# Delta rule on eight cores: three decay buffers instead of two, keys of the next head group projected among the joins, level scales begun in the chunk loop, norms by products with ones

### What does this kernel compute?

```python
q = _short_conv(hidden_states @ Wq, conv_q).reshape(B, T, H, DK)   # 4 taps, then silu
k = _short_conv(hidden_states @ Wk, conv_k).reshape(B, T, H, DK)
v = _short_conv(hidden_states @ Wv, conv_v).reshape(B, T, H, DV)
q = _l2norm(q) * SCALE
k = _l2norm(k)                      # x * rsqrt(sum(x * x) + 1e-6)
g_grouped = (hidden_states @ Wf1 @ Wf2).reshape(B, T, H, NG)       # NG = 8
g_eff = -jnp.exp(A_log)[:, None] * jax.nn.softplus(g_grouped + dt_bias.reshape(H, NG))
beta = jax.nn.sigmoid(hidden_states @ Wb)

def step(S, inp):
    qt, kt, vt, gt, bt = inp
    S = S * jnp.exp(gt)[..., None]
    err = jnp.einsum('bhk,bhkv->bhv', kt, S)
    delta = bt[..., None] * (vt - err)
    S = S + kt[..., None] * delta[:, :, None, :]
    ot = jnp.einsum('bhk,bhkv->bhv', qt, S)
    return (S, ot)
gate = (hidden_states @ Wg + bg).reshape(B, T, H, DV)
y = o * jax.nn.silu(gate)
y = y * jax.lax.rsqrt(jnp.mean(y * y, -1, keepdims=True) + EPS) * norm_w
return y.reshape(B, T, H * DV) @ Wo
```

### Which lines change?

Three buffers hold the decay tables, and the tables 0 to 2 of the next group are loaded during the present one. The suffix decays no longer go through DRAM and POOL: they are transposed once on PE, and DVE multiplies the transposed keys by them. Norms come from ACT's squares and products with a column of ones, instead of transposes with squares summed on ACT. Values are scaled on ACT, not DVE; the diagonal of Aqk is spread on ACT, and R (which now also serves as Qd) is cleared in part on ACT instead of whole on POOL. Level scales 0 and 1 of the next group's keys are put between the chunk steps on POOL. The projections of the next group are moved: 0 ahead of the elimination, 1 to 3 in it, 4 to 6 among the joins, 7 to 11 in the chunk loop (before: 0 to 3 in the elimination, 4 to 10 in the chunk loop, 11 ahead of the next group's norms). Level 0's pair product reads unscaled keys directly.

```diff
-    NL = LEVELS + 2
+    NL = LEVELS + 1
...
+    DECS = 3
+    GATES = (1, 0, 2, 3)
...
-        dec = nc.alloc_sbuf_tensor_at("dec", [P, 2, WIDE], F32, offset=gw.slab + 4 * (4 * KC * SLOTS * DH + 3 * WIDE))
+        dec = nc.alloc_sbuf_tensor_at("dec", [P, DECS, WIDE], F32, offset=gw.slab + 4 * (4 * KC * SLOTS * DH + 3 * WIDE))
...
-        Qd = sb("Qd", [P, CELLS, P])
...
         Tm = sb("Tm", [P, CELLS, HALF])
         R = sb("R", [P, CELLS, P])
...
+            def load_decay(grp, k):
+                j = dec_of(grp, k)
+                if k >= DECS:
+                    sp.wait_ge(scaled, NL * grp + k - DECS + 1)
+                    sp.wait_ge(q_scaled, LEVELS * grp + k - DECS + 1)
+                elif grp:
+                    sp.wait_ge(scaled, NL * grp + k - DECS + 1)
+                    if k == DECS - 1:
+                        sp.wait_ge(q_last, grp)
+                    else:
+                        sp.wait_ge(q_scaled, LEVELS * (grp - 1) + k - DECS + 1 + NL)
+                for b in range(SLOTS):
+                    head = SLOTS * grp + b
+                    src = decay_dram[k][head * NG:(head + 1) * NG, :].unsqueeze(0).broadcast_to([P // NG, NG, T])
+                    sp.dma_start(dec[:, j, b * T:(b + 1) * T], src).then_inc(dec_loaded[j], 16)
...
+                    load_values_weights(1)
+                load_decay(grp, 4)
+                load_decay(grp, 5)
+                load_decay(grp, 6)
                 if grp:
...
+                load_decay(grp, 7)
...
+                    gw.load_k(sp, grp + 1)
+                    gw.load_q(sp, grp + 1)
+                    load_decay(grp + 1, 0)
+                    load_decay(grp + 1, 1)
                     sp.wait_ge(gate_added, TPB * (grp + 1))
                     gw.load_gate(sp, grp + 1)
+                    load_decay(grp + 1, 2)
+                if grp + 2 < GROUPS:
+                    load_values_weights(grp + 2)
 
             groups(body)
...
+                d = dec[:, dec_of(grp, k), :]
+                pool.wait_ge(dec_loaded[dec_of(grp, k)], loads_of(grp, k))
+                if k == 0:
+                    if grp:
+                        pool.wait_ge(*QU.full(("far", grp - 1, SLOTS - 1)))
+                    for h in range(SLOTS):
+                        v = slice(h * T, (h + 1) * T)
+                        pool.wait_ge(silu_done, PRE * grp + SLOTS + h + 1)
+                        last = nc.gpsimd.tensor_tensor(up(KQ[0][:, 0, v], 1), up(KT[:, v], 1), up(d[:, v], 1),
...
+            def scale_next(c, grp):
+
+                pool.wait_ge(*DU.full(("o", grp - 1, c)))
+                pool.wait_ge(dec_loaded[dec_of(grp, 1)], loads_of(grp, 1))
+                last = nc.gpsimd.tensor_tensor(of_chunk(KQ[1][:, 0, :], c), of_chunk(KT[:, :], c),
+                                               of_chunk(dec[:, dec_of(grp, 1), :], c), ALU.mult)
+                if c == TPB - 1:
+                    last.then_inc(scaled, 1)
 
...
             def norms(which, grp):
 
-                pool.wait_ge(squared, 2 * SLOTS * grp + SLOTS * (which + 1))
+                pool.wait_ge(stat_taken, 2 * grp + which + 1)
                 v = slice(which * CELLS, (which + 1) * CELLS)
-                then(nc.gpsimd.tensor_scalar(ss[:, v], sq[:, v], 1e-6, None, ALU.add))
...
             def body(grp, more):
-                norms(0, grp)
-                if grp == 0:
-                    scale(1, grp)
-                for k in range(2, LEVELS):
+                for k in range(2, LEVELS + 1):
                     scale(k, grp)
-                if grp:
-                    pool.wait_ge(*TU.full(("u", grp - 1, TPB - 1)))
-                    nc.gpsimd.memset(R[:, :, :], 0.0).then_inc(R_cleared, 1)
...
-                    scale_y(c, grp)
-                    if more and c >= TPB - 2:
-                        pool.wait_ge(silu_done, PRE * (grp + 1) + 2 * SLOTS)
-                        scale(c - (TPB - 2), grp + 1)
+                scale_y(0, grp)
+                if more:
+                    scale(0, grp + 1)
+                    scale_next(0, grp + 1)
+                    scale_next(1, grp + 1)
+                scale_y(1, grp)
+                if more:
+                    scale_next(2, grp + 1)
+                scale_y(2, grp)
+                if more:
+                    norms(0, grp + 1)
+                    scale_next(3, grp + 1)
+                scale_y(3, grp)
...
+            def squares(grp, m):
+                which, b = divmod(m, SLOTS)
+                act.wait_ge(silu_done, PRE * grp + SLOTS * (1 + which) + b + 1)
+                if m >= 2:
+                    act.wait_ge(*sums_read(grp, m - 2))
+                elif grp:
+                    act.wait_ge(*sums_read(grp - 1, 2 * SLOTS - 2 + m))
+                nc.scalar.activation(squares_of[m % 2], (KT, QT)[which][:, b * T:(b + 1) * T], ACT.Square
+                                     ).then_inc(squared, 1)
+
...
+                def clear_joined():
+
+                    act.wait_ge(*TU.full(("u", grp - 1, TPB - 1)))
+                    zeros = Bc[SMALL - 1][:, :, 0:NEAR // 2].unsqueeze(2)
+                    for rows_, cols in ((near(0), near(1)), (near(2), near(3)), (LOWER, UPPER)):
+                        part = R[rows_, :, cols].rearrange("p i (a n) -> p i a n", n=NEAR // 2)
+                        last = nc.scalar.activation(part, zeros[rows_].broadcast_to(list(part.shape)), ACT.Copy)
+                    last.then_inc(R_cleared, 1)
+
+                def take_values(b):
+
+                    x = ("vt", grp, b)
+                    act.wait_ge(*PU.full(x))
+                    act.wait_ge(norm_ready, 2 * grp + 1)
+                    for i in range(4):
+                        t = 4 * b + i
+                        last = nc.scalar.activation(bv[:, t, :], PU.tile(x)[:, i * P:(i + 1) * P], ACT.Copy,
+                                                    scale=brk[:, t:t + 1])
+                    last.then_inc(bv_ready, 1)
...
+                act.wait_ge(diag_ready, grp + 2)
+                act.wait_ge(pairs_ready, SMALL * (grp + 1))
+                for j in range(NEARS):
+                    last = nc.scalar.activation(Aqk[near(j), :, near(j)], Aqc[near(j), :, :], ACT.Copy)
+                last.then_inc(aqk_spread, 1)
                 if more:
-                    silu(SLOTS - 1, grp + 1)
-                take_keys(2)
-                take_keys(3)
...
                     nc.scalar.activation(R[LOWER, EIGHT * h:EIGHT * (h + 1), UPPER], cells(bankT[LOWER, :], HALF),
                                          ACT.Copy, scale=-1.0).then_inc(r_whole, 1)
-
...
+                if more:
+                    tap(6, grp + 1)
+                    silu(5, grp + 1)
...
+            def norm(grp, m):
+
+                which, b = divmod(m, SLOTS)
+                units, x = sum_units(which), ("norm", grp, which)
+                pe.wait_ge(squared, 2 * SLOTS * grp + m + 1)
+                if b == 0:
+                    pe.wait_ge(*units.free(x))
+                for i in range(4):
+                    t = 4 * b + i
+                    last = mm(units.tile(x)[:, t:t + 1], squares_of[m % 2][:, i * P:(i + 1) * P], ones[:, 0:1])
+                last.then_inc(units.written if b == SLOTS - 1 else summed, 1)
+
+            for m in range(SLOTS):
...
-                            last = mm(out.rearrange("p (w n s) -> p w n s", w=2, s=s), kq[:, 0, :],
+                            last = mm(out.rearrange("p (w n s) -> p w n s", w=2, s=s),
+                                      kq[:, 0, :] if l else KT[:, tokens(t, j)],
                                       kq.rearrange("p w (n two s) -> p w n two s", two=2, s=s)[:, :, :, 1, :])
...
-                        last = nc.tensor.transpose(PU.tile(x)[:, i * P:(i + 1) * P], dec[:, 0, t * P:(t + 1) * P],
+                        last = nc.tensor.transpose(PU.tile(x)[:, i * P:(i + 1) * P], KT[:, t * P:(t + 1) * P],
                                                    ident[:, :])
...
+                gates(1, 0)
+                gates(1, 1)
                 if grp:
-                    project(PRE - 1, grp)
-                pe.wait_ge(g_loaded, 32 * (grp + 1))
-                norm(0)
-                norm(1)
+                    y_out(grp - 1, TPB - 2)
+                turn_keys(0)
                 gates(0, 0)
                 gates(0, 1)
-                norm(2)
+                level(0)
+                turn_keys(1)
                 if grp:
-                    y_out(grp - 1, TPB - 2)
                     y_turn(grp - 1, TPB - 1)
-                gates(1, 0)
-                gates(1, 1)
-                norm(3)
+                norm(grp, 4)
+                norm(grp, 5)
+                level(1)
+                turn_keys(2)
                 if grp:
                     y_out(grp - 1, TPB - 1)
-                level(0)
-                norm(4)
-                level(1)
-                norm(5)
-                norm(6)
-                for b in range(2, TPB):
```

(196 more changed lines are left out.)

270 lines of the change are left out of this document (119 added, 151 removed).

### What does the profiler show before the change?

The page is one execution under the profiler, slowest core; times in us unless marked ns, Lnnn a source line. Parts: engine busy times, 40 slices in busy tenths (PEclk is TensorE's granted clock), DMA queues, the critical chain, the costliest instruction groups (busy, mean ns, idle before and its releaser), DMA issues. The chain is left out here.

```text
span 1021.6 us, 22945 instructions; the slowest of 8 cores (996.2 to 1021.6 us)
## 1 busy us (share of the span) xinstructions
PE 850.6 (83%) x9259; PEld 620.3 (61%) x9259; DVE 551.7 (54%) x1248; ACT 436.6 (43%) x1194; POOL 386.1 (38%) x343
## 2 busy tenths in 40 slices
PE   6665888977989779898788797766998999997998
PEld 4224766646766567775677654444556566665887
DVE  4856664756847668377762232357884333333411
ACT  2553463634735337345461341126883333333211
POOL 0548470577704877038871210156601000000122
PEclk9797897978979879699885978987999999999899
DMA  5166903058130581303618014125820006000361
GB/s 130 63 152 148 203 19 83 0 150 211 48 83 2 146 212 50 83 1 105 169 43 334 1 29 147 57 56 122 252 79 1 1 15 249 1 1 1 108 213 40
DMA packets 57049, 97.24 MB, mean 95 GB/s; under 512 B 8112, under 2 KB 24272, under 8 KB 56784
## 3 DMA queue, kind: packets, MB, share of 16 engines
q1 hardware_dynamic: 56288, 94.46, 33.1%
q0 software_dynamic: 384, 1.05, 0.4%
q10 hardware_dynamic: 272, 0.26, 0.1%
HBM read 89.58 MB, written 7.62 MB: 95 GB/s over the span
## 5 line engine op out<-in xcount | busy, mean ns | idle before, releaser
L677 POOL TENSOR_TENSOR KQ<-KT,dec 128x512 f32<-128x512 f32 x128 | 180.7, 1443 | 33.4 <-DMA dec<-decay 28.6
L938 PE MATMUL bankP<-XT,W 128*128 128x512 f32 x192 | 102.6, 662 | 18.4 <-DVE VT L1310 8.5
L824 ACT ACTIVATE Qd<-Rc 32x256 f32<-32x256 f32 x160 | 66.0, 412 | 60.0 <-DVE Rc L1453 58.2
L938 PE MATMUL bankQ<-KQ 128*32 128x32 f32 (+2 forms) x2944 | 56.8, 214 | 41.7 <-issue 28.1
L2079 POOL TENSOR_TENSOR e_sg<-e_sg,e_share 128x256 f32<-128x256 f32 x16 | 11.5, 725 | 201.8 <-ACT e_sg L2066 199.3
L938 PEld LDWEIGHTS bankQ<-KQ 128*32 128x32 f32 (+1 forms) x2944 | 50.6, 124 | 55.6 <-issue 38.2
L718 POOL TENSOR_TENSOR yrs<-yms,mhalf 128x4 f32<-128x4 f32 x16 | 16.2, 1014 | 157.4 <-DVE yms L1331 157.4
L938 PEld LDWEIGHTS bankP<-XT,W 128*128 128x128 f32 x192 | 36.3, 210 | 59.1 <-issue 32.4
L1380 DVE TENSOR_TENSOR KQ<-QT,dec 128x1024 f32<-128x1024 f32 x28 | 40.9, 1462 | 40.2 <-DMA dec<-decay 36.1
L2716 ACT ACTIVATE c_s<-c_s,c_nmax 128x512 f32<-128x512 f32 x64 | 45.9, 717 | 23.5 <-DVE c_nmax L2794 23.5
L2019 PE MATMUL e_bank_up<-XT_hid,e_gu 128*128 128x256 f32 (+1 forms) x216 | 50.7, 393 | 0.3 <-DMA e_dn<-in_L_ffn_down 0.3
(11 more groups left out here) (343 smaller groups left out, 2063.5 us busy)
## 6 DMA issues: line engine op xcount, KB each, us to landing
dec<-decay SPq DMA_DIRECT2D x144, 256.0 KB, 5.7
s_all<-in_L_ffn_all SPq DMA_DIRECT2D x9, 768.0 KB, 10.4
e_gu<-in_L_ffn_gate_up SPq DMA_DIRECT2D x9, 736.0 KB, 7.9
l_W<-in_L_ffn_kv_wT SPq DMA_DIRECT2D x8, 512.0 KB, 8.0
e_dn<-in_L_ffn_down SPq DMA_DIRECT2D x9, 384.0 KB, 8.6
decay<-KQ SPq DMA_DIRECT2D x9, 256.0 KB, 2.1
W<-in_L_attn_Wv SPq DMA_DIRECT2D x4, 512.0 KB, 7.8
W<-in_L_attn_Wk SPq DMA_DIRECT2D x4, 512.0 KB, 7.2
```

The lines of the kernel that those rows point to most:

```text
L677: last = nc.gpsimd.tensor_tensor(out[:, v], a[:, v], b[:, v], ALU.mult)
L824: last = nc.scalar.activation(Qd[near(j), eight(h), near(j)], Rc[near(j), eight(h), :], ACT.Copy)
L938: return nc.tensor.matmul(out, lhsT, rhs, start=first, stop=last)
```

### What were the times without the change?

| | before |
|---|---|
| median of 3 runs | 1024.59 us (1021.58 to 1026.03) |
| the profiled execution | 1023.4 us, of its slowest core the span is 1021.6 us |
| spans of the eight cores | 996.2 to 1021.6 us |
| busy, PE / PE weight load | 850.6 us (83%) / 620.3 us (61%) |
| busy, DVE / ACT / POOL | 551.7 us (54%) / 436.6 us (43%) / 386.1 us (38%) |
| scales on POOL (128x512, 128 of them) | 180.7 us busy, 33.4 us idle before, of it 28.6 us for the decay DMA |
| query scales on DVE (128x1024, 28 of them) | 40.9 us busy, 40.2 us idle before, of it 36.1 us for the decay DMA |
| decay loads | 144 issues of 256 KB, median 5.7 us from issue to landing |

### What was predicted before the run?

Waits for decay tables, then GpSimd's key scales, were taken as the bound up to the elimination. Gains of 11 to 12, 2 and 5 us against 8 lost gave about 10 us in each of four groups: 1024.6 - 38 = 987 us (966 to 1010).

### What happened to the run time?

Run time went up by 4.4%.

| | before | after |
|---|---|---|
| median of 10 runs | 1022.4 us (1016.2 to 1026.0) | 1065.9 us (1060.5 to 1071.8) |
| ratio, 95% interval | | 1.0439 (1.0404 to 1.0473) |
| profiled execution, span of its slowest core | 1023.4, 1021.6 us | 1068.6, 1066.8 us |
| mean of the eight spans, mean granted clock | 1008.5 us, 0.898 | 1055.5 us, 0.877 |
| busy on the slowest core, PE / DVE / ACT / POOL | 850.6 / 551.7 / 436.6 / 386.1 us | 890.5 / 550.8 / 444.1 / 343.4 us |

What follows compares the result with a forecast made beforehand.

Steps and rivals of the forecast that it cites:

- TensorE is not the limit up to the elimination: First 45.5 us of a group's period: the scaling engines wait for decay tables (VectorE 5.98 us), then GpSimd's key scales pace.
- Level 0 is 6 us earlier, the elimination at about 231: Second group's levels: level 2 scaled at about 212, elimination at about 231 instead of 242.81, 11 to 12 us saved.
- Three projections out of the chunk loop, +5 us: Chunk loop: three projections move into waits of the joins, booked as 5 us gained a group.
- The sums by ones cost 2 us a group: Chunk loop: the sums by ones come into it, a loss of 2 us, within the -8 us booked together.
- The wait for U in each chunk step: Chunk loop: this wait is no longer filled with a projection, an estimated loss of 1 us a step.
- The last value convolution: Ahead of the inverse: this convolution, 2.31 us at 274.77, leaves the path, another 2 us gained.
- The way to be slower that was named: Levels stay bound by GpSimd and ACT's added work; 3 us more a group, about 1037 us; chance of slower 0.05.
- the earlier start: Levels: third buffer and early loads remove the wait for tables; elimination comes 11 to 12 us earlier in a group.

### Why was the prediction wrong?

The forecast was 987 us (966 to 1010); 1065.9 us was measured, and the sign was wrong.

**The main cause.** The new order of instructions on TensorE makes it wait where the old one hardly did. Twelve projections of the next group (products that make its keys, values and queries) are worked in between, each followed by a convolution on VectorE. In each of three chunk loops the last of them, projection 11, now waits 3.7 us for the convolution of projection 10, which VectorE does only in the same chunk step; in the old order the waits of projections for a convolution there were 1.4 and 0.3 us. In each group the last value transposes wait for ScalarE's scaling of the values (13.9 us in the four groups, mean over cores, against 5.0 us when VectorE did it in the old order), and the products of level 4, which are ready, stand behind them. Behind the first of these waits TensorE went on at the lower of its two clocks: projection 11 then took 3.78 us instead of 1.88, at a granted clock of 0.50 where it had been 1.00. Of the second, the levels show it: in the second group their granted clock was 0.73 as the change was made and 0.80 with level 4 between the transposes (means over cores). With both orders mended and nothing else changed (the convolution one chunk step earlier, level 4 between the transposes) the kernel took 1027.1 us, 1.0044 times the time before (0.9999 to 1.0090), where the change as made has 1.0439. That is 40 of the 43.5 us.

**The step that failed first: "TensorE is not the limit up to the elimination."** It was read from waits of the other engines. VectorE did wait 5.98 us for a decay table in the second group. But in the same 33.4 us of levels TensorE waited only 0.2 us for scaled keys; its idle time was 11.6 us of gaps inside its own runs of 128 products and 2.7 us for VectorE. In the groups two to four the tables came late for an engine that was hardly waited for (0.5 to 0.6 us a group); only in the first group did TensorE wait for scaled keys, 12.6 us (mean over cores). GpSimd's two levels of key scales, 11.94 us, were taken for the chain that sets the pace, but that very row has GpSimd waiting 2.65 us for TensorE. With nearly all decay loads cut to an eighth the kernel before got 15 us faster (ratio 0.985, 0.967 to 1.003), and by its profile the last group's first U came 17.4 us earlier; four groups that each wait 6 us or more for tables should have given 24 us or more. In the changed kernel the waits for tables are gone, 36.1 to 0.0 us on VectorE and 28.6 to none on GpSimd, and GpSimd now waits 40.6 us for TensorE.

**"Level 0 is 6 us earlier, the elimination at about 231", that is 12 us earlier.** Level 0 is the first of the five levels of pair products ahead of the elimination. From the first gate product to it, it went from 8.6 to 5.8 us; from projection 11, the group's first product before, it had been 12.1 us, and that projection now stands in the chunk loop. What had stood ahead of level 0 (an output projection, a transpose, the norms) moved between the levels, and projection 0 came ahead of the elimination. So the stretch from the first gate product to the elimination got longer, 42.0 to 47.6 us on one core. TensorE's busy time in the levels rose from 19.0 to 29.3 us, part of it by the clock (0.81 to 0.72). Work moved along the same engine's order is not saved.

**"Three projections out of the chunk loop, +5 us."** The term is near nothing. It was priced from a projection of 3.62 us, nearly twice the 1.88 us at full clock, and it left out that projection 11 moved the other way, into the last chunk step: seven projections were in the loop before and five are now, and the loops got longer, 122.9 to 129.5 us. With the three cut to 8 of 512 columns the kernel before stayed the same (1.0037, 0.9964 to 1.0110), and the changed kernel came to 1.0384 (1.0066 to 1.0702) instead of 1.0439. The joins, which were to cover them, went from 63.4 to 82.6 us over the four groups; 9.3 of the 19.2 us went with these columns. The clock bears on the rest: on one core of the changed kernel the same join instructions took 27.5 us at a granted clock of 0.54 and 15.0 us at 1.00.

**"The sums by ones cost 2 us a group."** Mis-sized. These are products of the squares with a column of ones, for the norms. A sum over one column took nearly as long as a product with 128: eight instructions 0.95 us against 1.05 us, both at full clock. Four such sums took 0.95 us at full clock and 1.84 us at half, where the four transposes they replace took 0.60 and 1.12 us; in the whole kernel the sums held TensorE for 37.9 us and the old norm transposes for 22.1 us (means over cores), 4 us a group. They also stand ahead of the very first gate product, which came 10.4 us later than before; with a quarter of these products it came 4.9 us later. With that quarter the changed kernel came down by about 20 us (1.0238, 1.0130 to 1.0345, instead of 1.0439). These 20 us are not part of the 40 above, as both mended orders keep the sums; whether the two would add was not run. The sums also bear on why the mended kernel is no faster than the one before: from the first gate product to the last group's first U TensorE is idle for 68.1 us instead of 87.1, yet busy for 111.2 us of the second group's period instead of 108.3 (means over cores).

**The wait for U in each chunk step** was booked at 1 us and measured 0.69 us. **The last value convolution** was to give 2 us as it left the path to the inverse. The elimination takes 1.7 us less a group, but it also holds one projection fewer (1.88 us at full clock), so no gain of the convolution is seen.

**The way to be slower that was named,** 1037 us with the levels bound by GpSimd and by ScalarE's added work, had a part of it right: ScalarE's scaling of the values did hold TensorE. It was a matter of the order and not of ScalarE's load: with level 4 put between the transposes, and the same work on ScalarE, TensorE waited 4.4 instead of 13.9 us and the kernel took 1044.0 us. GpSimd did not hold the levels (0.5 us of TensorE's waits in four groups).

**What the sum left out** are these two waits, which have no term in it, and their price in clock. From the first gate product to the last group's first U TensorE's idle time grew by only 4.4 us between before and after (87.1 to 91.5, means over cores), while the stretch grew by 38.5 us; the rest is busy time, part of it added work and part of it clock (0.87 to 0.83). 48 equal projection products took 24.7 us in a period before and 30.8 us after. The Trainium skill (TensorE: Matmul & The Clock Gate, Part 1) says that the throttled clock is the default and that activity releases it, with 1.2 and 2.4 GHz as the only two levels. The trace agrees: a projection that runs at one clock throughout takes 1.88 or 3.78 us, and the second value follows a wait. That a shorter wait at the right place is worth more than its length is what both mended orders showed: the waits that went are about 11 and 10 us, and the kernel got some 23 and 22 us faster.

Still open: why the joins come at a low clock. In the changed kernel it was 0.50 to 0.68 on seven of eight cores in the first two groups and 0.52 to 0.61 in the last; with a quarter of the sums it was 0.90 to 1.00 in the first group, and that stage took 15.5 instead of 22.4 us, so the sums bear on it, but how is not shown. The kernel before was not free of it either (0.50 to 0.88 in its four groups). Whether the mended order together with the old norms by transposes would be faster than before was not tried.

### What carries over to other kernels?

Before a wait of a helper engine is removed, look at the engine that sets the pace in the same stretch and ask what it waits for: if the helper is not its releaser, removing the wait brings little (here 15 us where over 40 were booked for the earlier start). When instructions are moved on an engine that runs in fixed order, check every moved one for a producer that comes later in another engine's order (here a convolution in the same step, a scaling behind four activations), and put ready work ahead of what must wait. On TensorE count each new wait with the work behind it at the lower clock.

### What was unexpected of the hardware?

- Runs of small pair products without a wait between them were interrupted, for up to 5.2 us before and 6.6 us after, 22.9 and 20.6 us in the four groups (means over cores). With the decay loads cut short it was 10.1 us, and 3.8 us at most. The page of the profile lists queues that carry instructions; in 60 us around the levels one moved 7 packets of 0.11 MB in all, so 16 KB each. The Trainium skill (Runtime: NRT & Kernel Launch, Instruction fetch mechanics) says that instructions are refilled in 16 KiB blocks and that this is mostly hidden. The size agrees. That the gaps are this refill, slowed by the tables' traffic, is argued from here and not shown.
- A product of one column is not cheap: 0.95 us for 8 instructions that stream one column each, with 128x128 weights to load for each, against 0.60 us for four transposes of 128 columns.
